# Moving the output-gate products ahead of the reads in a recurrence loop, with fewer idle products

### What does this kernel compute?

```python
def step(carry, x):                       # 16 heads, 8 x 8 state each
    pred = jnp.einsum('bhij,bhi->bhj', St, kt)
    delta = vt - pred
    S_new = at[..., None, None] * St + bt[..., None, None] * (kt[..., :, None] * delta[..., None, :])
    read = jnp.einsum('bhij,bhi->bhj', S_new, qt)
...
gate = jax.nn.sigmoid(og_in)              # og_in: the last 128 columns of hidden @ W_ctrl + b_ctrl
return (jnp.concatenate([m, vread], axis=-1) @ W_out + b_out) * gate
...
y_all = jnp.einsum('bsd,eod->bseo', x, expert_w) + expert_b     # 8 experts
y = jnp.take_along_axis(y_all, top1[:, :, None, None], axis=2)[:, :, 0, :]
out = y * weights[:, :, None]
```

### Which lines change?

The gate group of a step is issued by TensorE ahead of the expert sum, the read and the expert products of that step, not behind them. ScalarE takes the gate's sigmoid ahead of the half-tile scalings of its step. The idle products ahead of `reads(4)` go from 8 to 3 (each is an fp32 product, which the trace shows as two instructions).

```diff
-    FILL_AT = {0: 3, 1: 2, 2: 2, 3: 2, 4: 8, 5: 3, 6: 2}
+    FILL_AT = {0: 3, 1: 2, 2: 2, 3: 2, 4: 3, 5: 3, 6: 2}
...
-                for n in HALVES_AT.get(t, ()):
-                    expert_scale(n)
                 if GATE_AT < t <= GATE_AT + NG:
                     g = t - GATE_AT - 1
                     act.wait_ge(gate_mm, g + 1)
                     act.activation(gate[:, g * G:(g + 1) * G, :].rearrange("p t d -> p (t d)"), PS[:, 6, :],
                                    ACT.Sigmoid).then_inc(gate_ev, 1)
+                for n in HALVES_AT.get(t, ()):
+                    expert_scale(n)
...
-                if t in SUMS_AT:
-                    expert_sum(SUMS_AT[t])
-                if t > 1:
-                    reads(t - 2)
-                if t in EXPERTS_AT:
-                    experts(EXPERTS_AT[t])
                 if GATE_AT <= t < GATE_AT + NG:
                     g = t - GATE_AT
                     pe.wait_ge(pa_ev, JOB_EV["v3"])
                     if g:
                         pe.wait_ge(gate_ev, g)
...
                     m.then_inc(gate_mm, 1)
+                if t in SUMS_AT:
+                    expert_sum(SUMS_AT[t])
+                if t > 1:
+                    reads(t - 2)
+                if t in EXPERTS_AT:
+                    experts(EXPERTS_AT[t])
```

### What does the profiler show before the change?

How to read it: one execution, slowest core, us unless ns; L and a number is a source line. 1 busy time by engine, 2 the same in 40 slices (tenths; PEclk the granted TensorE clock), 3 DMA queues, 4 the chain that set the end, 5 groups by cost and what they waited for, 6 DMA issues and landing times.

```text
span 709.9 us, 15362 instructions
## 1 busy us (share of the span) xinstructions
PE 611.3 (86%) x5073; PEld 524.6 (74%) x5073; DVE 470.3 (66%) x1357; ACT 443.0 (62%) x1120; POOL 384.5 (54%) x433
## 2 busy tenths in 40 slices
PE   2869999959999699995899959897897799989996
PEld 2559999929999299882899835685776678768885
DVE  7543346753467524685321178979999999998856
ACT  3364566635667356661566757896977788786643
POOL 6453024450244502445244531378699999998974
PEclk9779999989999899996999988887999999999999
DMA  9974243116221262212122120000000000000002
GB/s 180 288 258 93 57 117 71 46 57 133 68 60 43 65 128 69 57 41 65 34 62 68 45 60 1 2 1 1 2 1 1 1 1 1 2 1 1 2 2 60
DMA packets 61950, 39.91 MB, mean 56 GB/s; under 512 B 9298, under 2 KB 57458, under 8 KB 61874
## 3 DMA queue, kind: packets, MB, share of 16 engines
q1 hardware_dynamic: 57394, 29.64, 17.8%
q0 software_dynamic: 4480, 9.30, 3.8%
HBM read 20.32 MB, written 18.59 MB: 55 GB/s over the span
## 4 chain that ended last, share of the span: by engine, by line
PE 57%; DVE 27%; ACT 7%; issue 4%; another core or an unknown queue 2%; POOL 2%; DVEq 0%; ACTq 0%; POOLq 0%
PE PS L2181 17%; PE PS L2166 16%; PE PS L2119 2%; PE PS L2085 2%; DVE W1s L1415 2%; DVE W1s L1446 2%; PE PS L2157 2%; DVE PS L1417 2%; DVE PS L1421 2%; DVE PS L1419 2%; DVE PS L1439 2%; ACT W1s L1826 2%; DVE W2s L1301 2%; PE PS L2109 2%
## 5 line engine op out<-in xcount | busy, mean ns | idle before, releaser
L711 POOL DMA_INDIRECT sorted_x<-xrow,pos x93 | 90.4, 972 | 178.6 <-DVE pos L1138 116.2
L2181 PE MATMUL PS<-W2s,hbuf 128*128 x992 | 140.2, 284 | 5.0 <-ACT hbuf L1644 5.0
L2166 PE MATMUL PS<-xTs,swt 128*128 128x128 f32 x992 | 131.5, 276 | 6.7 <-ACT xTs L1639 5.3
L2181 PEld LDWEIGHTS PS<-W2s,hbuf 128*128 128x128 f32 x992 | 126.7, 191 | 6.1 <-issue 5.9
L2166 PEld LDWEIGHTS PS<-xTs,swt 128*128 128x128 f32 x992 | 121.0, 192 | 8.5 <-DVE swt L1190 4.6
L1644 ACT ACTIVATE hbuf<-PS 128x512 f32<-128x512 f32 x124 | 73.9, 596 | 44.9 <-PE PS L2166 36.7
L1190 DVE COPY swt<-W1s 128x512 f32 x84 | 37.0, 441 | 90.7 <-PE PS L2166 76.5
L1651 ACT ACTIVATE xrow<-PS,hbuf 128x144 f32<-128x144 f32 (+1 forms) x124 | 46.8, 377 | 50.2 <-PE PS L2181 45.1
L2398 PE MATMUL PS<-ident,W1s 128*128 128x128 f32 x512 | 65.0, 282 | 3.9 <-POOL W1s L827 3.9
L2398 PEld LDWEIGHTS PS<-ident,W1s 128*128 128x128 f32 x512 | 61.7, 198 | 5.0 <-POOL W1s L827 4.3
L1826 ACT ACTIVATE W1s<-W1s,ab 128x128 f32<-128x128 f32 x168 | 51.3, 389 | 14.3 <-DVE W1s L1449 14.3
(11 more groups left out here) (395 smaller groups left out, 1380.7 us busy)
## 6 DMA issues: line engine op xcount, KB each, us to landing
hbuf<-sorted_x SPq DMA_DIRECT2D x124, 65.0 KB
sorted_x<-slotbuf SPq DMA_DIRECT2D x45, 130.0 KB, 3.3
W2s<-in_L_ffn_W_dram SPq DMA_DIRECT2D x16, 256.0 KB
W1s<-in_L_ffn_W_dram SPq DMA_DIRECT2D x1, 4096.0 KB
sorted_x<-slotbuf SPq DMA_DIRECT2D x1, 2015.0 KB, 14.2
sorted_x<-xrow,pos POOLq DMA_INDIRECT x109
xres<-in_L_attn_x_dram SPq DMA_DIRECT2D x4, 256.0 KB, 3.8
xrow<-results SPq DMA_DIRECT2D x4, 256.0 KB, 4.4
```

The source lines that it names most:

```text
L711: pool.indirect_dma_start(xs_dram[l + 1][:, :], bass.IndirectOffsetOnAxis(ap=pos[:, t:t + 1], axis=0), xrow[:, t % NR, 0:XW], None).then_i ...
L2166: m = pe.matmul(PS[:, 2 + n, f * P:(f + 1) * P], w1st[:, (c - 1) % WB, f * P:(f + 1) * P], xTs[:, n, :], start=True, stop=True)
L2181: m = pe.matmul(PS[:, 4 + n, 0:w], hTs[:, n, f * P:(f + 1) * P], W2s[:, f * YW:f * YW + (E - 1) * NF + w][:, bass.ds(w2, w)], start=(f == ...
```

### How fast was the old version?

| | |
|---|---|
| time, median of 3 runs | 710.72 us (708.78 to 711.68) |
| profiled execution: time, span | 711.68 us, 709.9 us |
| mean granted clock of TensorE | 0.945 |
| busy: TensorE, VectorE, ScalarE, GpSimd | 611.3, 470.3, 443.0, 384.5 us |
| one step of VectorE without extra work (508.25 to 513.32) | 5.07 us |
| step 8: last state update on VectorE (line 1449) ends | 523.69 + 0.68 = 524.37 us |
| step 9: VectorE idle before line 1437 | 1.15 us, until 528.20 |
| ScalarE, half tile of scaling, four activations (line 1877) | 1.14 us, from 523.05 |

### Faster or slower?

Slower: a run takes 0.51% more time than it did.

The changed kernel takes 715.42 us (median) against 710.67 us for the kernel before in the same series. The ratio is 1.0051, with a 95% interval of 1.0028 to 1.0075: slower by about 3.6 us, just over half a per cent. The ratio is taken over the fast executions of both kernels alone, so it is smaller than the quotient of the two medians. The profiled execution spans 713.8 us against 709.9 us.

What follows compares the result with a forecast made beforehand. VectorE's 32-step recurrence, needing ScalarE's decays, was taken as the bound. Later start 2.2, gate group 2 2.14, idle products -2.06, half clock about 1 and scaling 1.1 delayed step 9 by 1.7: 710.7 + 1.7 = 712.4; predicted 712.2, range 709.5 to 715.0 us.

Steps and rivals of the forecast that it cites:

- The rise of 1.7 us in its sum: Decays of step 9 start at 527.4 against 525.68 us, 1.7 us later, with nothing afterwards giving time back.
- the wait of step 9: Decays of step 9 start at 525.68 us behind the third gate sigmoid, state there at 524.37; only about 1.3 us winnable.
- the gate's stall: ScalarE at step 8: the gate's stall is swapped for a somewhat longer one of the scaling, which needs the expert products.
- steps 7 and 8 keep their pace: Steps 7 and 8 of the recurrence stay at VectorE's pace, about 5.07 us a step.
- A start of TensorE's run 2.2 us later: Gate group 1 must wait until ScalarE drains group 0 at 513.46 us; idle products began at 511.23 before.
- 1.1 forecast: Half of tile 0's scaling on ScalarE, between the expert products and the decays of step 9: 1.1 us.
- the same spell of TensorE at half clock: After TensorE's longer wait, the same half-clock spell as before, now over real products: about 1 us more.
- 526.3: End of the first expert products on TensorE: 525.3 us plus about 1 us for half clock.
- 3.29 x 5/8 = 2.06 us: Removing five of eight idle products ahead of the read of step 4 takes 2.06 us off TensorE's run.
- the same sum: First expert products' end: 523.01 + 2.2 later start + 2.14 gate group 2 - 2.06 idle products = 525.3, plus about 1 half clock.
- The way that the prediction named for a slower end: Low clock lasts through the moved gate groups and both reads; expert products some 2.5 us later still, about 715 us.
- The 0.17: Chance given to the whole kernel ending slower by over 0.5%; within 0.5% had 0.75, faster 0.08.

Runs made afterwards that it cites:

- sigmoid first: Changed kernel with ScalarE's sigmoid of gate group 0 ahead of the keep plane's two sigmoids at step 6; ratio 0.9975 to the kernel before, loop 178.31 us.

### Why was the prediction right about the path and too low in its sum?

The forecast was 712.2 us, with 709.5 to 715.0 as the range. The ratio of 1.0051 puts the changed kernel at 714.3 us on the forecast's base of 710.7, inside the range; the plain median of 715.42 us lies 0.4 us above it. The rise of 1.7 us in its sum was about half of the measured 3.6 us.

**Main cause.** TensorE's run to the first expert products, which ScalarE needs ahead of the decays of step 9, was done 4.84 us later than before (528.28 against 523.01 us, less the 0.43 us by which the loop began later in that profile). Its first product had to wait 4.28 us for ScalarE's sigmoid of gate group 0, and nearly all of a spell of 6.8 us at half clock fell on its work. VectorE's idle time at step 9, which waits for those decays, rose from 1.15 to 4.42 us; these 3.27 us stand against 3.6 us in the timed runs. With TensorE kept at work through that wait by 17 more idle products, and the new order untouched, the clock stayed at 1.00, the idle was 1.20 us, the loop 178.75 us (before 178.66, changed 181.66) and the time 0.9987 of the kernel before (0.9955 to 1.0018). So where the clock holds, the new order is no slower than the kernel before; the late start it brings (2.45 us) and the scaling (0.54 us) are then paid by the fewer idle products (1.12 us) and by the 1.89 us of half clock that the kernel before had itself. The late start is not even needed for the stall: with the read put back ahead of the gate group at step 6 alone, the run started as early as before, half clock fell on it for 3.4 and then 6.8 us, and the idle was 4.63 us.

**Right: what bounds it, and where the stall goes.** The prediction said that VectorE's 32-step loop bounds the kernel, that only the wait of step 9, about 1.3 us, was to be won, and that the gate's stall would be swapped for a longer one of the half-tile scaling, which waits for the first expert products. That is what the trace after has: 3.58 us of ScalarE's idle time end with the expert products, and the decays follow. It also said that steps 7 and 8 keep their pace; they took 5.98 and 5.07 us against 5.99 and 5.09.

**Right: the later start and the end on ScalarE.** A start of TensorE's run 2.2 us later was forecast, and it was 2.45. The scaling took 1.02 us from its start to that of the decays, against 1.1 forecast.

**Wrong: the price of half clock.** The forecast took the same spell of TensorE at half clock again as before and charged about 1 us more for it, since it would fall on real products. The spell was 6.8 us long, not 3.4, and the run took 3.25 us longer than the same products do at full clock, 1.36 us more than before. The expert products ended at 528.28 - 0.43 = 527.85 us on the clock of the kernel before, where 526.3 was forecast.

**Wrong: what the five idle products give back.** They were valued at 3.29 x 5/8 = 2.06 us, their duration in a row that ran mostly at half clock. But the spell was 6.8 us long with 3 and with 8 idle products, so real products moved into it where idle ones were taken out. With the 8 idle products put back into the changed kernel, the idle time rose by 1.13 us, which is their price at full clock. So 2.06 should have been 1.12. With both terms set right the same sum reads 523.01 + 2.45 + 2.14 - 1.12 + 1.36 = 527.84 us, and with the 1.06 us of scaling behind it the decays start 3.2 us later than before, where 1.7 was forecast.

**The way that the prediction named for a slower end,** half clock through the moved gate groups and both reads, the expert products some 2.5 us later still and about 715 us, came in part: half clock lasted through gate group 1, the idle products and the first read, until about 521.5 us, and ended ahead of gate group 2; the expert products were 1.55 us later than the 526.3 us of the forecast. The 0.17 for a result slower by over 0.5% was low for what became 0.51% (0.28 to 0.75). The Trainium skill, in "TensorE: Matmul & The Clock Gate", section "What's actually happening", says that a clock gate passes all pulses or half of them, by how busy TensorE has been recently, and that the point of change shifts with where the first product happens to fall. The rows agree as to the two levels, 0.50 and 1.00, with values between them only where a window holds a change; and the spell's place did shift: it began 0.6 us behind the wait in the changed kernel, and 2.9 us before the end of a wait of 4.18 us in the kernel with the old order, 3 idle products and the wait added.

**Not settled.** Why the spell was twice as long in the changed kernel stays open. The length of a wait does not by itself set what follows. Behind waits of 4.2 us the half clock lasted 6.8 us in three kernels, behind 1.7 to 2.1 us it lasted 3.4 us in three; but behind 0.78 us (old order put back at step 6) it lasted 6.8 us and behind 2.36 and 1.62 us (sigmoid first) it did not fall at all. Each of these is one profiled execution. A spell can differ without any change: at step 3, where all eight kernels still run the same program, TensorE waits for GpSimd, and half clock there lasted 3.4 us in three profiles (behind waits of 2.74 to 2.83 us) and 6.8 us in five (behind 3.18 to 3.35 us). So the 1.36 us more of half clock are measured in one execution of each kernel, and that the new order brings them every time is not shown; what is shown in timed runs is the loss, and that it goes when TensorE is kept at work through the wait. The timed runs agree in rank with the profiled loops for the changed kernel, the one with TensorE kept at work and the one with the sigmoid moved ahead. The kernel with the old order at step 6 (ratio 1.0015, 0.9984 to 1.0046, loop 181.92) they can't tell from either side. About 0.4 us of the longer span lie behind the loop and were not followed up.

### What carries over to other kernels?

When work on an in-order engine is moved, look first at what its new head waits for: here gate group 1 came to the front of its step and found its bank still full, so everything behind it, the products of the critical path too, began 2.45 us later. Price work that follows a wait of TensorE at both levels of the clock, each with its own chance. Filler taken out of a spell at half clock need not win its duration there: here the spell was 6.8 us long with 3 and with 8 idle products, and five of them were worth 1.1 us, their price at full clock. Filler is worth its place while TensorE would otherwise be waiting (17 idle products took VectorE's idle time from 4.42 to 1.20 us, and the timed runs show no cost of them); behind the wait, ahead of real products, five of them cost 1.1 us in the profile.

### What did the runs show of the hardware, unexpected?

All spells at half clock near steps 6 and 7 were 3.4 or 6.8 us long, in half-microsecond windows of six profiles, whether TensorE worked through them or idled through 2.9 us of one. At step 3, where the program is the same, the kernel before was back at full clock soon after 491 us, and the changed kernel was not before 494 us (windows view, before and after):

```profile
491.20:494.70 3.50, 3.50 (x40) 2.67 (x41) 3.43 (x5) 0.96 (x3) 3.50 (x2) 0.98 0.00 0
```

```profile
491.00:494.20 3.20, 3.20 (x39) 2.98 (x40) 3.17 (x5) 0.00 (x0) 3.20 (x2) 0.50 0.00 0
```

An instruction of VectorE stretched from 0.42 to 2.35 us. The rescaling of the keys (line 1346, both inputs in SBUF) takes 0.42 us at its shortest. At step 27, in the changed kernel with 8 idle products, it began 0.30 us behind GpSimd's product and ended 0.28 us after it (timelines of both engines):

```profile
631.42 2.37 POOL L827 TENSOR_TENSOR W1s<-xrow,kT 128x1024 f32<-128x1024 f32 x1
```

```profile
631.72 2.35 DVE L1346 TENSOR_TENSOR PS<-qT,wraw 128x256 f32<-128x256 f32 x1
```

The Trainium skill, in "SBUF — State Buffer", section "Who interferes with whom", says that an instruction of VectorE with two SBUF inputs contends with one of GpSimd that reads SBUF, and that the later one is blocked for the whole of the other. These rows agree. VectorE's subtractions and product in the loop (lines 1437, 1446 and 1449), which have one input in PSUM, kept about 0.68 us beside the same GpSimd product. The stretch explains the larger of the odd differences between steps: 1.9 us at step 27 in this kernel and in the one with the added wait (2.35 and 2.32 us for this instruction against 0.44 before), as the two engines then meet at another point, and the 0.55 us that the changed kernel got back at step 23 (0.42 us for this instruction against 0.97 before).
